# Attention on one Trainium2 core: sheared position tables read in groups of 64 rows, probabilities and values in two fp32r parts, tables with constant edges

## The diff under test

The tables get 64 constants at a row's end before they are written (320 values a row), and each is read back in two groups of 64 rows, 320 values a row. The triangle is thus in what is read, and GpSimd's additions fall away; the constants farther off are copied by GpSimd, or read as a broadcast column by the transposes. The position tables stay in SBUF, and the products that make the tables use all 128 rows, with zeros for the other head. Writes are issued by SyncE, four heads ahead. The probabilities after the transpose are split in two fp32r parts (ACT rounds, DVE subtracts), the values likewise in the projection stage, and the product with the values is two fp32r matmuls of 98 columns of weights; the halves of the context are added in the next stage. The core of the diff:

```diff
-        HPT = 4
+        HPT = 8
+        RING = 4
-        AHEAD = 3
-        LEAD, TLEAD = TT + 2, TT
+        AHEAD = 4
+        LEAD = 7
+        LAG = 2
-        tab = [sb(f"at_tab{u}", [P, 2, S], F32R) for u in range(2)]
+        tab = sb("at_tab", [P, PAIRS, 3, S], F32R)
-        genC = [sb(f"at_genC{i}", [P, TT, S]) for i in range(HPT)]
+        genC = [sb(f"at_genC{i}", [P, TT, ROW]) for i in range(2)]
...
-                    a = d[t][i, P - k:P - k + size]
-                    src = bass.AP(a.tensor, a.offset, [[PITCH - 1, P], [P * PITCH, TT], [1, WIN]])
...
+                for g in range(GROUPS):
+                    r = slice(EDGE * g, EDGE * g + EDGE)
+
+                    for t, first, dst, done in (("scrC", EDGE, CS[i][r, SPAN - P + EDGE * g:], c_sheared[i]),
+                                                ("scrP", EDGE - 1, PS[i][r, 0, EDGE * g:], p_sheared[i])):
+                        a = d[t][i, EDGE * g * PITCH + first:]
+                        src = bass.AP(a.tensor, a.offset, [[PITCH - 1, EDGE], [P * PITCH, TT], [1, ROW]])
...
+                nc.gpsimd.tensor_copy(genC[i][:, :, 0:EDGE],
+                                      genC[i][:, :, EDGE:EDGE + 1].to_broadcast([P, TT, EDGE]))
+                nc.gpsimd.tensor_copy(genP[i][:, :, S:ROW],
+                                      genP[i][:, :, S - 1:S].to_broadcast([P, TT, EDGE])).then_inc(edged, 1)
...
+                for r in range(1, TT):
+                    w = (r - 1) * P + P - EDGE
+                    nc.gpsimd.tensor_copy(CS[i][:, col(r, 0):col(r, w)],
+                                          genC[n % 2][:, r, EDGE:EDGE + 1].to_broadcast([P, w]))
+                nc.gpsimd.tensor_copy(PS[i][:, 0:TT - 1, ROW:PSW],
+                                      genP[n % 2][:, 0:TT - 1, S - 1:S].to_broadcast([P, TT - 1, PSW - ROW]))\
+                    .then_inc(filled, 1)
...
-                nc.scalar.activation(probsT[n % 2][:, :, qb * P:(qb + 1) * P], b_T[tr % 2][:, :]
-                                     .rearrange("p (k q) -> p k q", q=P), ACT.Copy).then_inc(copied, 1)
+                nc.scalar.activation(p_hi[n % 2][:, :, qb * P:(qb + 1) * P], b_T[k % 2][:, :]
+                                     .rearrange("p (k q) -> p k q", q=P), ACT.Copy).then_inc(rounded, 1)
...
+                nc.vector.tensor_tensor(p_lo[n % 2][:, :, s], b_T[k % 2][:, :].rearrange("p (k q) -> p k q", q=P),
+                                        p_hi[n % 2][:, :, s].bitcast(F32), ALU.subtract).then_inc(lowered, 1)
...
-                        last = nc.vector.tensor_scalar(dst[:, col(r, lo):col(r, hi)], ones[:, 0:hi - lo],
-                                                       src[:, r, c0:c0 + 1], None, ALU.mult)
...
-                    nc.tensor.matmul(b_X[n // 2][r:r + rows, :],
-                                     val[n // 2][:, kb, DKS * (n % 2):DKS * (n % 2) + rows],
-                                     probsT[n % 2][:, kb, :], start=kb == 0, stop=kb == TT - 1)\
+                for part in (p_hi, p_lo):
+                    mm = nc.tensor.matmul(b_X[u][0:CXR, :], val[u][:, kb, 64 * j:64 * j + CXR], part[n % 2][:, kb, :],
+                                          start=j == 0 and kb == 0 and part is p_hi,
+                                          stop=j == 1 and kb == TT - 1 and part is p_lo)
...
+                        nc.vector.tensor_copy(v[:, :, t, :, 0, 0:DK], vf[:, t, :]
+                                              .rearrange("p (h j e) -> p h j e", h=PAIRS, j=2)).then_inc(v_rounded, 1)
...
+                nc.gpsimd.tensor_tensor(ct[u][:, :, :], ct[u][:, :, :], cl[u][:, :, :], ALU.add).then_inc(joined, 1)
```

More of the change, by code:

```diff
@@ L36 @@
 S = 2 * SPAN
-PITCH = S + SPAN
-WIN = PITCH
+EDGE = 64
+GROUPS = P // EDGE
+ROW = S + EDGE
+PITCH = EDGE + S + EDGE
+PSW = 3 * P
+VROWS = 2 * DKS
+CXR = 64 + VROWS
 CSW = SPAN + T * TT + SPAN
@@ L543, in build_attention @@
-        sheared = [[sem(f"at_sheared{k}{i}") for i in range(HPT)] for k in "CP"]
-        filled, fixed, tri_made = sem("at_filled"), sem("at_fixed"), sem("at_tri_made")
+        edged, filled = sem("at_edged"), sem("at_filled")
+        written = [sem(f"at_written{i}") for i in range(RING)]
+        c_sheared = [sem(f"at_c_sheared{i}") for i in range(RING)]
+        p_sheared = [sem(f"at_p_sheared{i}") for i in range(RING)]
         scored, biased, exped, turned = sem("at_scored"), sem("at_biased"), sem("at_exped"), sem("at_turned")
-        copied, summed, paired = sem("at_copied"), sem("at_summed"), sem("at_paired")
+        rounded, lowered, summed, paired = sem("at_rounded"), sem("at_lowered"), sem("at_summed"), sem("at_paired")
@@ L596, in load_vals @@
-            def load_vals(pair, u):
[L598 to L606, removed]
-                    a = d[t][i, P - k:P - k + size]
-                    src = bass.AP(a.tensor, a.offset, [[PITCH - 1, P], [P * PITCH, TT], [1, WIN]])
-                    b = dst[i][:, :]
-                    sp.dma_start(bass.AP(b.tensor, b.offset, [list(b.ap[0]), [T + SPAN, TT], [1, WIN]]),
-                                 src).then_inc(sheared[k][i], 16)
+            sp.dma_start(tab[:, :, 0, :].bitcast(F32), d["tabs"][:, :, 0, :].rearrange("g p s -> p g s"))\
+                .then_inc(consts, 16)
@@ new lines, in _, with load_pair @@
+            for j in range(2):
+                sp.dma_start(tab[64 * j:64 * j + 64, :, 1 + j, :].bitcast(F32),
+                             d["tabs"][:, 64 * j:64 * j + 64, 1, :].rearrange("g p s -> p g s"))\
+                    .then_inc(consts, 16)
+            def load_pair(pair, u):
+                for j in range(2):
+                    sp.dma_start(st[u][64 * j:64 * j + 48, j::2 - j, :].bitcast(F32),
+                                 d["stack"][bass.ds((2 * pair + j) % HEADS, 1)].squeeze(0)
+                                 .rearrange("z r t -> r z t")).then_inc(head_in[u], 16)
@@ L643, in _ @@
[L643 to L649, removed]
+                    write(it, n + AHEAD)
+                    if n % 2 == 1:
+                        pair = it * (HPT // 2) + n // 2
+                        sp.wait_ge(scored, at(TT * (m + 1)))
+                        sp.sem_inc(issued, 1)
+                        load_pair(pair + RING, n // 2)
+                        sp.wait_ge(paired, at(pair))
+                        sp.sem_inc(issued, 1)
+                        store((pair + HEADS // 2 - 1) % (HEADS // 2), (n // 2 + 1) % 2)
+                        load_vals(pair + 1, (n // 2 + 1) % 2)
@@ new lines, in _ @@
+                    shear(it, n + AHEAD - 1)
+            sp.wait_ge(paired, at(HEADS // 2))
+            store(HEADS // 2 - 1, 1)
+            for i in range(RING):
+                sp.wait_ge(head_in[i], dma_at(2 * (HEADS // 2 // RING + 1)))
+                sp.wait_ge(written[i], dma_at(2 * (HEADS // RING + 1)))
+                sp.wait_ge(c_sheared[i], dma_at(GROUPS * (HEADS // RING + (i < RING - 1))))
+                sp.wait_ge(p_sheared[i], dma_at(GROUPS * (HEADS // RING + (i < RING - 1))))
@@ L650, in _ @@
             for u in range(2):
-                sp.wait_ge(val_in[u], dma_at(TURNS + 1 - u))
-                sp.wait_ge(ctx_out[u], dma_at(2 * (TURNS + u)))
+                sp.wait_ge(val_in[u], dma_at(2 * (HEADS // 4 + 1 - u)))
+                sp.wait_ge(ctx_out[u], dma_at(2 * (HEADS // 4 + u)))
         @block.gpsimd
         def _(pool):
+            for u in range(RING):
+                nc.gpsimd.memset(st[u][:, :, :].bitcast(F32), 0.0)
+            nc.gpsimd.memset(tab[:, :, 1:3, :].bitcast(F32), 0.0)
@@ L656, in _ @@
             for u in range(2):
[L657 to L668 removed]
+                nc.gpsimd.memset(cx[u][:, :], 0.0)
@@ L669, in fix, with edge @@
+                nc.gpsimd.memset(val[u][:, :, :].bitcast(F32), 0.0)
+            for i in range(RING):
+                nc.gpsimd.memset(PS[i][:, :, :], 0.0)
+            for i in range(RING):
+                last = nc.gpsimd.memset(CS[i][:, :], 0.0)
+            last.then_inc(cleared, 1)
+            def edge(it, n):
+                m, i = it * HPT + n, n % 2
                 pool.wait_ge(c_out, at(2 * m + 2))
                 pool.wait_ge(p_out, at(2 * m + 2))
-                pool.wait_ge(fixed, at(m))
@@ L679, in fix @@
-                pool.wait_ge(tri_made, at(2 * m + 2))
-                for k, (dst, src, c0) in enumerate(tables):
-                    b = dst[:, :]
-                    o = bass.AP(b.tensor, b.offset + (col(1, 0) if k == 0 else col(0, P)),
-                                [list(b.ap[0]), [T + P, TT - 1], [1, P]])
-                    pool.wait_ge(sheared[k][i], dma_at(m // HPT + 1))
-                    last = nc.gpsimd.tensor_tensor(o, o, tri_val[:, k, :, :], ALU.add)
-                last.then_inc(fixed, 1)
+                pool.sem_inc(edging, 1)
@@ L731, in _ @@
             for n in range(AHEAD):
                 for half in range(2):
-                    p_copy(n, n, half)
-                write(n, n)
-            for t in range(LEAD):
```

(90 more changed lines are left out.)

343 lines of the change are left out of this document (165 added, 178 removed).

## The program it belongs to

```python
Q, K, V = heads(h @ Wq.T + bq), heads(h @ Wk.T + bk), heads(h @ Wv.T + bv)    # 16 heads of 16
rel = arange(t)[None, :] - arange(t)[:, None]
rel_pos = clip(rel + 128, 0, 255)
p2c_pos = clip(-rel + 128, 0, 255)
scores = einsum('bhqd,bhkd->bhqk', Q, K) * scale
c2p = take_along_axis(einsum('bhqd,shd->bhqs', Q, pos_key) * scale, rel_pos, axis=-1)
p2c = take_along_axis(einsum('bhkd,shd->bhks', K, pos_query) * scale, p2c_pos, axis=-1)
probs = softmax(scores + c2p + swapaxes(p2c, -1, -2), axis=-1)
ctx = einsum('bhqk,bhkd->bhqd', probs, V)
```

## The kernel as it stood

| | |
|---|---|
| median of 3 runs | 6503.77 us (6496.32 to 6506.06) |
| the profiled execution | 6494.53 us, span 6492.7 us |
| PE, PEld busy in the span | 88%, 59% |
| DVE, ACT, POOL busy in the span | 50%, 40%, 25% |
| DMA traffic | 1185.49 MB, mean 183 GB/s |

### Its profile

One profiled execution on the slowest core, in us unless ns is written; L12 is line 12 of the kernel. 1 busy time (PEld: TensorE's weight loads), 2 busy tenths in 40 slices (PEclk: granted clock), 3 DMA queues, 4 the chain that ended last, 5 costly groups with the idle time before them and its releaser, 6 DMA issues. The chain is left out here.

```text
span 6492.7 us, 101891 instructions
## 1 busy us (share of the span) xinstructions
PE 5712.6 (88%) x27980; PEld 3856.6 (59%) x27980; DVE 3244.1 (50%) x6637; ACT 2618.5 (40%) x4210; POOL 1648.6 (25%) x1436
## 2 busy tenths in 40 slices
PE   5445899999998999899999866899999999999999
PEld 3433444444444444444444455688888888888888
DVE  3343455444445455445454467455555555555555
ACT  1112444444444444444444411344444434443434
POOL 0002233232232223222322211222222222222222
PEclk7767999999999999999999967899999999999999
DMA  4546787787878778787888733333333333333333
GB/s 107 176 165 211 246 252 245 247 252 247 248 246 247 245 246 249 244 247 246 250 249 249 240 110 115 131 106 120 109 120 120 108 119 107 124 102 123 103 123 108
DMA packets 787840, 1185.49 MB, mean 183 GB/s; under 512 B 46352, under 2 KB 629297, under 8 KB 787692
## 3 DMA queue, kind: packets, MB, share of 16 engines
q1 hardware_dynamic: 513084, 912.41, 44.9%
q10 hardware_dynamic: 274736, 272.86, 12.8%
HBM read 808.88 MB, written 376.25 MB: 183 GB/s over the span
## 5 line engine op out<-in xcount | busy, mean ns | idle before, releaser
L720 ACT ACTIVATE at_probs<-at_scores,at_negmax 128x512 f32<-128x512 f32 x1030 | 743.0, 721 | 1517.6 <-DVE at_negmax L783 1505.2
L783 DVE CUSTOM_DVE_ANT_0 at_scores<-at_bS,at_CS 128x512 f32<-128x512 f32 x1030 | 707.7, 688 | 1152.0 <-PE at_bS L839 1145.6
L876 PE MATMUL at_bX<-at_probsT,at_val 128*32 128x512 f32 (+1 forms) x2048 | 1115.2, 627 | 119.3 <-ACT at_probsT L728 119.2
L1339 POOL TENSOR_TENSOR ex_wlo<-ex_raw,ex_whi 128x768 fp32r<-128x768 f32 x266 | 494.1, 1859 | 1686.4 <-ACT ex_whi L1366 1686.4
L1382 ACT ACTIVATE ex_hidhi<-ex_hid 128x512 fp32r<-128x512 f32 x528 | 333.9, 632 | 1074.0 <-DVE ex_hid L1403 1035.5
L1397 DVE SCALAR_TENSOR_TENSOR ex_gated<-ex_pu,ex_raw,ex_silu 128x512 f32<-128x512 f32 x528 | 396.7, 751 | 702.9 <-ACT ex_silu L1378 542.6
L834 PEld LDWEIGHTS at_bS<-at_st 64*128 64x128 f32 x1030 | 194.8, 189 | 923.3 <-issue 639.1
L685 POOL TENSOR_TENSOR at_CS<-at_CS,at_tri_val 128x384 f32<-128x384 f32 x259 | 259.0, 1000 | 1772.7 <-DMA at_CS<-scrC 1772.7
L848 PE MATMUL at_bT<-at_ident,at_probs 128*128 128x128 f32 x4112 | 640.7, 280 | 0.0
L1443 PE MATMUL ex_po<-ex_whi,ex_hidhi 128*128 128x256 f32 x2112 | 612.4, 290 | 25.8 <-DVE ex_hidlo L1406 23.7
L839 PE MATMUL at_bS<-at_ident,at_PS 128*128 128x128 f32 x3346 | 609.9, 296 | 0.0
(11 more groups left out here) (169 smaller groups left out, 8950.7 us busy)
## 6 DMA issues: line engine op xcount, KB each, us to landing
at_CS<-scrC SPq DMA_DIRECT2D x259, 768.0 KB, 4.5
at_PS<-scrP SPq DMA_DIRECT2D x259, 768.0 KB, 6.5
ex_share<-wT SPq DMA_DIRECT2D x267, 512.0 KB, 4.3
scrC<-at_genC ACTq DMA_DIRECT2D x260, 512.0 KB, 4.2
scrP<-at_genP ACTq DMA_DIRECT2D x260, 512.0 KB, 5.4
ex_raw<-in_wexp SPq DMA_DIRECT2D x267, 385.0 KB, 3.1
at_st<-stack SPq DMA_DIRECT2D x260, 192.0 KB, 5.8
at_tab<-tabs SPq DMA_DIRECT2D x260, 128.0 KB, 6.5
```

The costliest lines, as they stand in the source:

```text
L720: nc.scalar.activation(probs[t % 2][:, :], scores[t % 2][:, :], ACT.Exp, bias=negmax[:, qb:qb + 1], scale=-1.0).then_inc(exped, 1)
L783: nc.vector.tensor_tensor_reduce(out=scores[t % 2][:, :], in0=b_S[t % 2][:, :], in1=CS[n % HPT][:, col(qb, 0):col(qb, T)], scale=-SCALE, s ...
L876: nc.tensor.matmul(b_X[n // 2][r:r + rows, :], val[n // 2][:, kb, DKS * (n % 2):DKS * (n % 2) + rows], probsT[n % 2][:, kb, :], start=kb = ...
L1339: nc.gpsimd.tensor_tensor(w_lo[j][:, :], raw[j][:, 0:WCOLS], w_hi[j][:, :].bitcast(F32), ALU.subtract).then_inc(w_split, 1)
```

## Timing with the edit

About level: a run takes 0.26% more time than it did.

On the same chip the changed kernel takes 6515.24 us (median of 9 runs, 6503.77 to 6526.74) and the kernel before 6499.43 us (6484.29 to 6507.83). The ratio is 1.0026, with a 95% interval of 1.0014 to 1.0038: the change is slower by 0.26%. The profiled execution of the change has a span of 6511.4 us. The experiments further on ran on other chips, where the kernel before took 6483 to 6486 us, some 0.2% less than here; each is given with its ratio to it.

A forecast was written before the change was run, and what follows sets the result against it. PE and DMA were to share attention's limit at 10.9 us a head, 330 us less in all; about 60 us more around attention made 6504 - 330 + 60, about 6235 us, with a range of 6070 to 6400 us.

The forecast's parts named there:

- 330 us off attention: Attention, 256 heads: each head 1.3 us less, from 12.2 to 10.9 us, or 330 us in all.
- 60 us more around it: Stages around attention: about 25 us in projections, 20 us in clearing before attention's first load, 15 us in joining the context.
- the bytes of a head stay at 3 MB: Attention's transfers: writes grow by a quarter and sheared reads shrink by a sixth, so a head still moves 3 MB.
- its transfers at 9.8 us of the DMA engines: Attention's DMA limit per head: 80% of 12.2 us is 9.8 us of all engines.
- a head at 10.9 us: Attention: PE and DMA share the limit at 10.9 us a head, 1.3 us less than before.
- may add up to 1 us: Attention's value loads: pieces of 136 bytes may add up to 1 us to a head's 9.8 us of DMA.
- 10.2 to 10.7 us a head for PE alone: TensorE in attention: shorter value products and fewer waits would let PE alone allow 10.2 to 10.7 us a head.
- the fp32r product at 0.42 us: Product with the values: two fp32r products, 0.84 or perhaps 0.75 us a tile for 0.98; 0.6 to 0.9 us less a head.
- the 25 expected: Projection stage: eight more DVE operations a sequence, in a chain where PE is busy for only 46%, cost about 25 us.
- the 20 expected: Before attention: more clearing ahead of its first load costs about 20 us.
- the 15 expected: After attention: joining the context costs about 15 us.
- The way to the slower side: Attention: small pieces and twice as many sheared transfers fill DMA queues; 12.7 us a head, near 6690 us; slower given 0.10.

## Afterwards

### Why the prediction was wrong

The prediction was 6235 us, 330 us off attention and 60 us more around it, with a range of 6070 to 6400 us. The kernel took 6515.24 us, after 6499.43 us: 80 us off attention and about 103 us more around it.

**The main cause of the outcome: the changed transfers.** In attention the DMA engines moved 248 GB/s at a busy share of 0.99, where the kernel before moved 246 GB/s at 0.80, and all the waits that the trace names for TensorE were for the sheared tables and the values (141 us of 500). The largest part in that is that each table is read in two groups of 64 rows. With 128 constants at a row's end and one read of 128 rows, a kernel that carries 18% more bytes took 6187.52 us and moved 328 GB/s; that kernel with only its reads split into two of 64 rows took 7016.74 us and moved 251 GB/s. It isn't the only part: taken out of the changed kernel the split was worth 328 us, and a second queue (315 us) or value loads in whole rows (336 us) was worth about as much. Neither whole rows in the writes (6663.68 us) nor rows 2048 bytes apart (6520.95 us) brought anything back. In the changed kernel's trace, a stretch of such reads moves 214 GB/s and one of writes 364 GB/s, both with the DMA engines full. A head reads 1.31 MB so; an estimate from these two rates is 6.1 us where 3.6 us would do.

The Trainium skill, SBUF — State Buffer, "Door 1: The DMA port swizzle", says that a transfer to partitions 0 to 63 or to 64 to 127 reaches 8 of the 16 DMA ports of SBUF, so that 64 rows go no faster than 32. An estimate from the Trainium skill's counts of ports is half the rate for such a read. The traces agree: the stretches of reads of 64 rows moved 199 to 214 GB/s, where the kernel with reads of 128 rows moved 394 to 400 GB/s in stretches with its engines full. No trace here shows the ports, so the mechanism stays theirs; the price of the split is measured. The two reads of the lower 64 rows are also issued one after the other, ahead of those of the upper 64; another order wasn't tried.

**The step that failed: that the bytes of a head stay at 3 MB, and so its transfers at 9.8 us of the DMA engines.** The prediction added up to 1 us for small pieces and set a head at 10.9 us; it took 11.93 us. The step took the price of a byte over from transfers of another shape: reads of 128 rows, values in rows of 544 bytes, and writes in a second queue. The bytes did stay (2.96 MB a head for 3.00). Their price rose from 9.8 us to 11.8 us a head (0.99 x 11.93 us), and with these transfers attention could get no shorter than that.

**Values in pieces of 136 bytes "may add up to 1 us": the size was too small.** With their loads cut to one partition of 128, in a kernel that doesn't compute the context, a head was 1.33 us shorter (6162.67 us); loaded in rows of 1088 bytes and laid out by GpSimd they cost next to nothing (6179.17 us). Loading them one pair of heads earlier took the waits for them away and gave 0.5% in all, since the same wait came up at the sheared table. The pieces' own time on the engines is only part of their price: 16 ns each, 0.5 us a head. Most of the rest is in gaps, 41 us of 500, in which at most four packets were under way; with the values in whole rows these were 0.6 us. That the gaps come from SyncE, which took 1.7 us to issue each load in pieces and issued the next reads after them, is the likely reading and isn't shown.

**One queue for all transfers was not priced at all.** SyncE now issues the writes too, into the queue of the reads, and the sum had no term for it. With the writes issued by ACT in a queue of their own the kernel took 6200.14 us, at 280 GB/s. The Trainium skill, DMA: Bandwidth & Descriptors, "Issuing engines are not separate DMA queues", says that issuing from several engines saves only the time of the issue itself; here that time isn't small, for SyncE spent 430 of 500 us issuing in the changed kernel and 268 us with the writes on ACT, but more than it was saved. The rate with full engines rose as well: with the second queue the windows from 2000 to 2020 us moved 291 to 293 GB/s at shares of 1.03 to 1.06, where the single queue moved reads at 214 and then writes at 364 GB/s, an estimate of 270 GB/s for equal bytes of both. Whether it is the second queue, the other issuing engine, or that writes no longer stand among the reads in one order, is open.

**These remedies don't add, and why is settled only in part.** Each of the three (whole reads, whole value rows, a second queue) alone brings a head to 10.6 to 10.7 us. Two together, the second queue and the whole value rows, gave 10.78 us and 6204.88 us; there DVE and ACT waited 145 and 148 us of 500 until a write had left the two table buffers, and TensorE waited for them. With the second queue alone that wait was already there, 128 and 116 us, so this remedy stopped at the buffers; that fits with the other adding nothing to it. Whole value rows, or whole reads, alone stop elsewhere: TensorE still waits for the sheared tables and the values, 107 and 112 us of 500, with the DMA engines full (shares of 1.07 and 0.98). Why these stop at the same value isn't settled. Whole reads together with either of the others were not tried.

**TensorE: right in direction, far too small in size.** The prediction had 10.2 to 10.7 us a head for PE alone: between two waits it did a head's four steps in 7.18 us. The estimate took the fp32r product at 0.42 us from one that stood before short transposes; in the new order two such products start 0.31 us apart, and the product with the values takes 0.54 us a tile for 0.98 before, 1.8 us less a head. The other steps are shorter too: four transposes of the second table, of the same shape, take 0.50 us of PE in the kernel before (2060.48 to 2060.98) and 0.35 us in the changed one (2013.81 to 2014.16); why isn't shown. This couldn't show in the time, since the transfers were the limit. The granted clock fell too, from 0.95 to 0.78 over 2000 to 2500 us. In the changed kernel it was 0.51 from 2000 to 2010 us, with waits of 2.8 and 3.7 us, and 0.98 from 2010 to 2020 us, with none: it went with the waits.

**Around attention: 103 us for the 60 us expected.** The projections took 22 us more for the 25 expected. From their last normalised tile to the first table product of attention it took 80 us in place of 47, so 32 us more for the 20 expected: GpSimd's clearing takes 24 us in place of 11, and the first load is issued after it, where before it was issued 2 us into it. The stage with the joining of the context and the routing took 51 us more for the 15 expected; the trace shows a part. DVE's normalising operation (po_hn), of the same shape, takes 1.43 us on average over this stage in place of 0.99 us, 25 us more in sum; one took 2.43 us beside GpSimd's addition of the two halves of the context, where its shortest takes 0.40 us. The rest is open. Attention's real gain of 80 us was used up by these.

**The way to the slower side was named with its mechanism** (small pieces, twice as many transfers, TensorE waiting and its clock falling), at 6690 us, and was given one chance in ten. It was the mechanism that came true, at a smaller size: 11.93 us a head, not 12.7 us. It named the number of transfers, though, and not the 64 rows that each reaches.

### What to carry to other kernels

When the DMA share is already 0.8, price transfers by their shape and not by their bytes: how many partitions each reaches, how long its pieces are and which queue it is in. Keep reads at all 128 partitions even when that takes more bytes: here 18% more bytes in whole reads made 5% less time for the whole kernel. A faster compute engine is worth only what the next limit leaves, so compute that limit with the transfers that the new kernel will really make, and clear or prefetch so that the stages around it don't pay the gain back.

### What the runs showed that was not expected

- A DMA share of 0.98 to 0.99 is no ceiling of the rate: 248, 280 and 328 GB/s were moved at it, and with whole value rows the share read 1.07. It is the time packets are under way, and it stays full when each of them takes longer.
- The same rows in reads of 64 partitions in place of 128: 77.5 ns a packet in place of 60.1 ns over all traffic, and 829 us more. A stretch of such reads moved 199 GB/s with full engines, one of writes in the same kernel 386 GB/s.
- 512 pieces of 136 bytes cost 1.33 us a head, but were under way for only 16 ns each, 0.5 us a head of the 16 engines. A written row of 1024 bytes took 48 ns in the kernel before (25.7% of 16 x 500 us over 42594 packets). Pricing small packets by the mean of all (67 ns) gave 2.1 us.
- Issue slows as well when the engines are full: an issue of a sheared read to at_CS took SyncE a median of 0.39 us in the kernel before and 1.43 us after, though it carries half as many rows. In all, issuing took SyncE 93 us of 500 before and 430 us after. That a full queue holds it up is the likely reading; no run shows it.
